# Graph network kernel: of 25 gathered columns per chunk, ScalarE copies two and VectorE one, from finished addresses

## The chip, the cores and the metric

The kernel runs on one core of a Trainium2 chip. The metric is the device time in microseconds of one execution, as the median of several runs; the range of the runs stands beside it. A profile is one further execution, with its own time.

## The reference

Two layers of edge-conditioned message passing on a graph with 12500 nodes of 96 features and 400000 edges of 32 features, sorted by destination:

```python
def _egnn_conv(x, src, dst, edge_attr, W_msg, W_edge, W_root, b):
    msg = x[src] @ W_msg + edge_attr @ W_edge
    agg = jax.ops.segment_max(msg, dst, num_segments=x.shape[0])
    agg = jnp.where(jnp.isneginf(agg), 0.0, agg)
    return agg + x @ W_root + b

h = jnp.maximum(_layernorm(x, axis=-1), 0.0)
c1 = leaky_relu(_egnn_conv(h, src, dst, edge_attr, W1_msg, W1_edge, W1_root, b1))
c2 = leaky_relu(_egnn_conv(c1, src, dst, edge_attr, W2_msg, W2_edge, W2_root, b2))
return x + c2
```

Everything is float32. `src` and `dst` are int32.

## The kernel before

Each of the 128 partitions holds 3125 consecutive edges, and a chunk is 25 columns of edges, one edge per partition in each column. A layer has 125 chunks, in a ring of three slots; the loops run over 41 rounds of three chunks, and two chunks are left. Three node passes lie around the two edge passes: the normalisation, which also fills the table of `x @ W_msg` rows in DRAM (`msg_table`) and the transposed features in SBUF (`feat_t`, 96 partitions by 12500 nodes); the pass between the layers, which fills both anew; and the last one.

In an edge pass the five engines work on a chunk like this:

- POOL issues one indirect DMA for each of 24 columns (L386). It fetches the row of `msg_table` of 128 source nodes into `rows`. It waits for the ids of the chunk and, for the slot, for PE's last use of it three chunks before.
- The 25th column isn't gathered by DMA. ScalarE loads 32 node numbers from `picks` into registers (L702), works out an address for each in one register instruction (L704), and copies that node's column of `feat_t` into a column of `pick_t` (L705), 128 copies a chunk. PE multiplies `pick_t` by `W_msg` itself (L548).
- PE turns the edge features (L520, into `turn_a` and `turn_b`, from where ScalarE copies them to `attr_t`, L724 to L727), multiplies them by `W_edge` (L540), and adds the gathered rows by a matmul with the identity (L543), four columns to a PSUM bank. In layer 0 it also counts edges per node with a matmul of one-hots (L507).
- VectorE runs the segmented maximum along the columns (L958), one instruction for each, and in layer 0 makes the one-hots (L935, L938).
- SP loads ids, picks and edge features, and stores the finished chunk (L280 to L294).

The order on each engine is that of the code: loops written out by hand, joined by semaphores. On ScalarE a chunk is half of the picks, `pen`, the three copies of `attr_t`, and the other half of the picks. The last chunk of a layer waits for its gathers group by group. After it a seam between partitions is mended, which POOL starts with a gather from the stored runs (L401).

Of the kernel before, what the change touches and what calls it, by code (L numbers as in the profile page):

```python
# [20 lines left out]

# [6 lines left out]
F32 = mybir.dt.float32  # L28
BF16 = mybir.dt.bfloat16
I32 = mybir.dt.int32  # L30
ACT = mybir.ActivationFunctionType
AX = mybir.AxisListType

P = 128
N, D = 12500, 96
# [10 lines left out]
GT = 5  # L46
# [16 lines left out]
PICKED = 1  # L63
TG = T - PICKED
BATCH = 32
# [18 lines left out]

def freed_columns(g):
# [7 lines left out]
assert P * EPP == E and CHUNKS * T == EPP and LEFT > 0 and len(BANK_OF) == NQ and T % 4 == 1 and P % BATCH == 0  # L93


def build(nc, x, src, dst, edge_attr, w_msg, w_edge, w_root, bias, out):
    with ExitStack() as ctx:  # L97
# [12 lines left out]

        msg_table = [nc.dram_tensor(f"msg_table{l}", (N, D), F32).ap() for l in range(2)]
# [9 lines left out]
        src_columns = src.rearrange("(p k t) -> k t p", p=P, t=T)  # L121
# [4 lines left out]

        ident = sb("ident", [P, P])
# [19 lines left out]
        x_in = rows[0:NP, :, :].rearrange("p c n -> p (c n)")[:, 0:NR * GT * D].rearrange("p (b n) -> p b n", b=NR)  # L147
        node_in = sb("node_in", [P, NR, GT * D])
        msg_out = sb("msg_out", [NP, NR, GT * D])

        feat_t = sb("feat_t", [D + 1, N])
        feat_by_tile = feat_t[:, :].rearrange("d (p n) -> d n p", n=NODES)
        picks = sb("picks", [1, RING, PICKED * P], I32)
        pick_t = sb("pick_t", [D, RING, PICKED * P])
# [42 lines left out]
        ones_made = sem("ones_made")  # L197
        hot_made, hist_done, hist_added = sem("hot_made"), sem("hist_done"), sem("hist_added")
# [17 lines left out]
        class EdgePhase:  # L216

            def __init__(s, name):
                s.attr_loaded, s.ids_loaded = sems(name + "_attr_loaded", RING), sems(name + "_ids_loaded", RING)
                s.picks_loaded, s.picked = sems(name + "_picks_loaded", RING), sem(name + "_picked")  # L220
# [17 lines left out]

        def gathered_by(ph, last, c, t):


            return ph.last_gathered[t // 4] if last and c == LAST else ph.gathered[c]
# [10 lines left out]
        edges = [EdgePhase("edge0"), EdgePhase("edge1")]  # L253
# [5 lines left out]
        def _(sp):  # L259
# [16 lines left out]
            def ids_loads(ph, i, c):  # L276

                k = RING * i + c
                wait_slot(sp, ph.gathered[c], 16 * TG * i)
                sp.dma_start(ids[:, c, :], src_chunks[:, k, :]).then_inc(ph.ids_loaded[c], 16)  # L280

                wait_slot(sp, ph.picked, k - RING + 1)
                with nc.allow_non_contiguous_dma(reason="one column of src on one partition"):
                    sp.dma_start(picks[:, c, :].rearrange("o (a p) -> o a p", p=P),
                                 src_columns[bass.ds(k, 1), TG:T, :]).then_inc(ph.picks_loaded[c], 16)

# [58 lines left out]
        def _(pool):  # L345
# [28 lines left out]
            def gather_edges(ph, table, tables_stored):  # L374
# [51 lines left out]

            gather_edges(edges[0], msg_table[0], norm.stored)
# [8 lines left out]
        def _(pe):  # L436
# [74 lines left out]
            def edge_pass(ph, layer):  # L511
                def step(i, slots=RING, last=False):
                    for c in range(slots):
                        k = RING * i + c

                        pe.wait_ge(ph.attr_loaded[c], 16 * (i + 1))
                        wait_slot(pe, ph.copied, 3 * k)
                        for g, (t, n) in enumerate(QUADS):
                            into = turn_a if g < 4 else turn_b
                            tr = pe.transpose(into[0:n * DE, (g % 4) * P:(g % 4 + 1) * P],  # L520
                                              attr[:, c, t * DE:(t + n) * DE], ident[:, :])
                            if g in (3, NQ - 1):
                                tr.then_inc(ph.turned, 1)
# [4 lines left out]
                        one_by_one = last and c == LAST  # L528
                        if not one_by_one:
                            pe.wait_ge(ph.gathered[c], 16 * TG * (i + 1))  # L530
                        for g, (t, n) in enumerate(QUADS):
                            if one_by_one and layer == 0 and g == HISTOGRAM_LAST:
                                histogram(k)
                            rest = max(0, min(n, TG - t))
# [7 lines left out]
                            if rest:  # L542
                                mm = pe.matmul(to[:, 0:rest * D], ident[:, :], rows[:, c, t * D:(t + rest) * D],  # L543
                                               start=False, stop=True)
                            for u in range(max(t, TG), t + n):
                                if u == TG:
                                    pe.wait_ge(ph.picked, k + 1)
                                mm = pe.matmul(to[:, (u - t) * D:(u - t + 1) * D],  # L548
                                               pick_t[:, c, (u - TG) * P:(u - TG + 1) * P], w_msgs[layer][:, :],
                                               start=False, stop=True)  # L550
                            mm.then_inc(ph.msg_ready, 1)

                step(0)
# [41 lines left out]
        def _(act):  # L595
            act.dma_start(w_msgs[0][:, :], w_msg[0]).then_inc(w_loaded, 16)

# [98 lines left out]

            ids_of = [act.alloc_register(f"pick{n}") for n in range(BATCH)]

            def pick(ph, c, first, last):

                for at in range(first, last, BATCH):
                    act.load(ids_of, picks[0:1, c, at:at + BATCH])  # L702
                    for n in range(BATCH):
                        node = act.snap(ids_of[n], min_val=0, max_val=N - 1)  # L704
                        ins = act.copy(pick_t[:, c, at + n:at + n + 1], feat_t[0:D, bass.ds(node, 1)])  # L705
                return ins

            def edge_pass(ph, turned, setup=None):
                def step(i, slots=RING):
                    for c in range(slots):  # L710
                        k = RING * i + c

                        wait_slot(act, ph.msg_ready, NQ * (k - RING + 1))
                        act.wait_ge(ph.picks_loaded[c], 16 * (i + 1))
                        apart(act)
                        pick(ph, c, 0, PICKED * P // 2)
                        if setup is not None and isinstance(k, int) and k == 0:
                            setup()
# [4 lines left out]
                        act.wait_ge(ph.turned, 2 * k + 1)  # L723
                        act.copy(attr_t[:, c, 0:4 * P], turn_a[:, 0:4 * P]).then_inc(ph.copied, 1)  # L724
                        act.wait_ge(ph.turned, 2 * k + 2)
                        act.copy(attr_t[:, c, 4 * P:(NQ - 1) * P], turn_b[:, 0:(NQ - 5) * P]).then_inc(ph.copied, 1)
                        act.copy(attr_t[0:DE, c, (NQ - 1) * P:NQ * P], turn_b[0:DE, (NQ - 5) * P:(NQ - 4) * P]  # L727
                                 ).then_inc(ph.copied, 1)
                        pick(ph, c, PICKED * P // 2, PICKED * P).then_inc(ph.picked, 1)

                act.wait_ge(turned, NT * NG)
                step(0)
                with act.Fori(1, FULL) as i:
                    step(i)
                step(FULL, LEFT)
# [13 lines left out]
        def _(dve):  # L749
# [124 lines left out]
            def prepare_edges():  # L874
                dve.memset(end_ids[:, :, :], ZERO)
# [48 lines left out]
            def edge_pass(ph, layer):  # L924
# [18 lines left out]
                def step(i, slots=RING, last=False):  # L943
                    for c in range(slots):
# [21 lines left out]

                step(0)
# [63 lines left out]
```

## Time and profile before

| | us |
|---|---|
| median of 3 runs | 7895.56 |
| range of the runs | 7894.23 to 7895.84 |
| the profiled execution's own time | 7905.36 |
| its span | 7903.6 |
| POOL busy | 5913.8 (75%) |
| ScalarE busy | 3685.2 (47%) |
| PE busy | 3542.4 (45%) |
| VectorE busy | 2892.3 (37%) |

[...]

### The profile page before, as it was taken

What the parts mean: (1) busy time and instruction counts of PE and PEld (TensorE: products, weight loads), DVE (VectorE), ACT (ScalarE), POOL (GpSimd) and SP (SyncE); (2) the same over time, 40 slices, a digit from 0 to 9 for tenths busy, and PEclk for the clock granted to TensorE, in tenths of its full rate; (3) what the DMA queues carried; (4) which work ended last, traced back from release to release, by engine and by line L of the source; (5) the groups of instructions that cost most, each with busy time, mean ns of one, the idle gap of its engine ahead of it and who ended that gap; (6) DMA issues with size and microseconds to landing.
All of it is one profiled execution on the core that took longest, in us unless ns stands there. A gap on an engine that the chain in (4) does not pass through costs nothing. (4 is left out here: it accounts for less than half of the span.)

```text
span 7903.6 us, 123956 instructions
## 1 busy us (share of the span) xinstructions
PE 3542.4 (45%) x12882; PEld 2268.6 (29%) x12882; DVE 2892.3 (37%) x7095; ACT 3685.2 (47%) x33142; POOL 5913.8 (75%) x6254
## 2 busy tenths in 40 slices
PE   5454444544445444444644344343433434343343
PEld 4333333333333333333532222222222222222223
DVE  5544444444444444444322222222222222222222
ACT  4444444444444444444344444444444444444441
POOL 6777777777777777777777777777777777777776
PEclk9666666666666666666666666666666666666665
DMA  3333333333333333333323333333333333333333
GB/s 106 96 99 92 97 93 97 96 94 98 93 97 92 97 99 93 97 92 97 85 81 97 92 98 92 96 92 97 99 92 96 92 97 96 93 98 92 96 90 103
DMA packets 359316, 750.36 MB, mean 95 GB/s; under 512 B 182440, under 2 KB 195196, under 8 KB 326716
## 3 DMA queue, kind: packets, MB, share of 16 engines
q0 software_dynamic: 198528, 305.34, 17.6%
q1 hardware_dynamic: 150448, 422.60, 15.3%
q10 hardware_dynamic: 9612, 16.35, 0.7%
q14 instruction: 714, 5.85, 0.2%
q8 instruction: 14, 0.23, 0.0%
HBM read 422.02 MB, written 321.80 MB: 94 GB/s over the span
## 5 line engine op out<-in xcount | busy, mean ns | idle before, releaser
L386 POOL DMA_INDIRECT rows<-msg_table,ids x6000 | 5686.0, 948 | 1855.4 <-issue 1842.0
L705 ACT COPY pick_t<-feat_t 96x1 f32 x32000 | 3310.9, 191 | 2171.5 <-issue 2171.5
L958 DVE SCALAR_TENSOR_TENSOR run<-run,pen,bank 128x96 f32<-128x96 f32 x6250 | 1968.2, 315 | 4737.7 <-PE bank L543 4383.5
L540 PE MATMUL bank<-w_blocks,attr_t 128*128 128x384 f32 (+1 forms) x3500 | 1691.8, 571 | 3305.0 <-DMA rows<-msg_table,ids 3223.3
L540 PEld LDWEIGHTS bank<-w_blocks,attr_t 128*128 128x128 f32 (+1 forms) x3500 | 768.9, 234 | 3950.3 <-issue 3522.6
L543 PE MATMUL bank<-rows,ident 128*128 128x384 f32 x3000 | 1457.9, 573 | 0.0
L724 ACT COPY attr_t<-turn_a 128x512 f32<-128x512 f32 x250 | 146.5, 586 | 1724.6 <-PE turn_a L520 1724.6
L543 PEld LDWEIGHTS bank<-rows,ident 128*128 128x128 f32 x3000 | 695.7, 232 | 556.6 <-issue 286.2
L507 PE MATMUL spare_bank<-hot 128*125 128x100 bf16 x3125 | 362.8, 308 | 885.2 <-DVE hot L938 885.2
L507 PEld LDWEIGHTS spare_bank<-hot 128*125 128x125 bf16 x3125 | 342.6, 228 | 921.1 <-DVE hot L938 920.7
L935 DVE TENSOR_TENSOR hot<-iota_bank,node_p 128x3125 bf16<-128x3125 f32 x125 | 426.6, 3413 | 10.4 <-issue 10.3
L938 DVE TENSOR_TENSOR hot<-iota_bank,node_j 128x2500 bf16<-128x2500 f32 x125 | 344.0, 2752 | 0.0
L418 POOL DMA_INDIRECT node_in<-run_rows,end_ids x200 | 193.5, 968 | 65.9 <-issue 54.3
L520 PE MATMUL turn_a<-ident,attr 128*128 128x128 f32 x1000 | 151.6, 273 | 1.1 <-ACT msg_out L648 0.7
L473 PE MATMUL bank<-w_root,feat_t 97*125 97x96 f32 x400 | 100.3, 436 | 78.4 <-DVE node_in L837 78.4
L520 PE MATMUL turn_b<-ident,attr 128*128 128x128 f32 x750 | 123.4, 274 | 0.0
L520 PEld LDWEIGHTS turn_a<-ident,attr 128*128 128x128 f32 x1000 | 118.8, 148 | 1.6 <-ACT msg_out L648 0.9
L473 PEld LDWEIGHTS bank<-w_root,feat_t 97*125 97x125 f32 x400 | 95.2, 325 | 82.8 <-DVE node_in L837 82.7
L548 PE MATMUL bank<-w_msg,pick_t 96*128 96x96 f32 x500 | 115.4, 312 | 0.0
L462 PE MATMUL bank<-w_msg,feat_t 96*125 96x96 f32 x400 | 98.8, 433 | 1.4 <-ACT feat_t L638 1.4
L837 DVE TENSOR_TENSOR node_in<-node_in,bank 125x480 f32<-125x480 f32 x40 | 26.2, 654 | 199.1 <-DMA node_in<-run_rows,end_ids 199.1
L462 PEld LDWEIGHTS bank<-w_msg,feat_t 96*125 96x125 f32 x400 | 95.6, 326 | 2.6 <-issue 2.1
(96 smaller groups left out, 751.2 us busy)
## 6 DMA issues: line engine op xcount, KB each, us to landing
run_rows<-run SPq DMA_DIRECT2D x248, 1200.0 KB, 4.5
attr<-in_edge_attr SPq DMA_DIRECT2D x250, 400.0 KB, 3.3
rows<-msg_table,ids POOLq DMA_INDIRECT x6000, 2.5
msg_table<-msg_out ACTq DMA_DIRECT2D x40, 234.4 KB
out<-msg_out ACTq DMA_DIRECT2D x20, 234.4 KB
rows<-in_x SPq DMA_DIRECT2D x20, 210.0 KB
msg_out<-in_x SPq DMA_DIRECT2D x20, 210.0 KB
ids<-in_src SPq DMA_DIRECT2D x250, 12.5 KB, 1.7
```

The costliest lines, as they stand in the source:

```text
L386: pool.indirect_dma_start(out=rows[:, c, t * D:(t + 1) * D], out_offset=None, in_=table, in_offset=bass.IndirectOffsetOnAxis(ap=ids[:, c, ...
L418: pool.indirect_dma_start(out=node_in[:, b, j * D:(j + 1) * D], out_offset=None, in_=run_rows, in_offset=bass.IndirectOffsetOnAxis(ap=end_ ...
L462: mm = pe.matmul(bank[b % 2][0:NP, j * D:(j + 1) * D], feat_by_tile[0:D, GT * q + j, :], w_msgs[layer][:, :], start=True, stop=True)
L473: mm = pe.matmul(to[0:NP, j * D:(j + 1) * D], feat_by_tile[:, GT * q + j, :], w_roots[layer][:, :], start=True, stop=True)
L507: mm = pe.matmul(spare_bank[0:NP, 0:NODES], hot_p[:, t, :], hot_j[:, t, :], start=(t == 0), stop=(t == T - 1))
L520: tr = pe.transpose(into[0:n * DE, (g % 4) * P:(g % 4 + 1) * P], attr[:, c, t * DE:(t + n) * DE], ident[:, :])
L540: pe.matmul(to, attr_t[0:n * DE, c, g * P:(g + 1) * P], w_blocks[layer][0:n * DE, 0:n * D], start=True, stop=False)
L543: mm = pe.matmul(to[:, 0:rest * D], ident[:, :], rows[:, c, t * D:(t + rest) * D], start=False, stop=True)
L705: ins = act.copy(pick_t[:, c, at + n:at + n + 1], feat_t[0:D, bass.ds(node, 1)])
L935: dve.tensor_tensor(hot_p, iota_bank[:, 0:NP].unsqueeze(1).to_broadcast([P, T, NP]), node_p[:, bass.ds(T * k, T)].unsqueeze(2).to_broadcas ...
L938: dve.tensor_tensor(hot_j, iota_bank[:, 0:NODES].unsqueeze(1).to_broadcast([P, T, NODES]), node_j[:, bass.ds(T * k, T)].unsqueeze(2).to_br ...
L958: dve.scalar_tensor_tensor(out=run[:, c, t * D:(t + 1) * D], in0=was, scalar=pen[:, c, t:t + 1], in1=bank[BANK_OF[g]][:, s * D:(s + 1) * D ...
```

## The change

POOL gathers 22 columns in most chunks, and 23 in every third chunk of layer 0. The remaining ones are copied from `feat_t`: the last two columns by ScalarE in each chunk, and the one before them by VectorE, where it isn't gathered. The node numbers are turned into byte addresses once, on VectorE, after the normalisation (from `src`, loaded into a part of `rows` that is free then), stored in DRAM as `pick_table`, and loaded a chunk at a time, four columns side by side on one partition. Both engines load them 8 at a time, two batches ahead of the copies that use them, and the loaded word is the address itself. On PE, the transposes of the edge features stand one chunk ahead, and with them ScalarE's copies of `attr_t`. The scratch for POOL's DMA descriptors is 8192 bytes of a partition. [...]

```diff
-PICKED = 1
-TG = T - PICKED
-BATCH = 32
+POOL_COLUMNS = [[22, 22, 23], [22, 22, 22]]
+WORDS = 2
+FROM = T - 2 * WORDS
+DVE_WORD, ACT_WORD = range(WORDS)
+SCRATCH = 8192
+LOADED = 8
...
+def halves(tg, word):
+    return [h for h in range(2) if FROM + 2 * word + h >= tg]
...
+        def pick(engine, copy, c, word, which):
+            def loaded(h, at):
+                addresses = [engine.alloc_register(f"address{next(serial)}") for _ in range(LOADED)]
+                engine.load(addresses, picks_by_column[0:1, c, 2 * word + h, at:at + LOADED])
+                return [engine.snap(a, donate=True, min_val=feat_at, max_val=feat_at + 4 * (N - 1),
+                                    guaranteed_mod_val=0, out_of_modulus=4) for a in addresses]
+
+            batches = [(h, at) for h in which for at in range(0, P, LOADED)]
+            ready = [loaded(*batches[0]), loaded(*batches[1])]
+            for b, (h, at) in enumerate(batches):
+                for n, address in enumerate(ready.pop(0)):
+                    to = (2 * word + h) * P + at + n
+                    ins = copy(pick_t[:, c, to:to + 1], feat_bytes[:, bass.ds(address - feat_at, 4)].bitcast(F32))
+                if b + 2 < len(batches):
+                    ready.append(loaded(*batches[b + 2]))
+            return ins
...
+            sp.wait_ge(addresses_made, 1)
+            sp.dma_start(pick_table, pick_addresses[:, :]).then_inc(table_stored, 16)
+            sp.wait_ge(table_stored, 16)
...
-                        for t in range(TG):
+                        for t in range(ph.tg[c]):
                             pool.indirect_dma_start(
...
+            pool.wait_ge(addresses_made, 1)
             gather_edges(edges[0], msg_table[0], norm.stored)
...
+                        if not (last and c == LAST):
+                            turn_attr(*((i, c + 1) if c + 1 < RING else (i + 1, 0)))
...
             act.dma_start(w_msgs[0][:, :], w_msg[0]).then_inc(w_loaded, 16)
+            act.dma_start(src_i, src_rows).then_inc(src_loaded, 16)
...
+                        if ph.by_act[c]:
+                            wait_slot(act, ph.msg_ready, NQ * (k - RING + 1))
+                            act.wait_ge(ph.picks_loaded[c], 16 * (i + 1))
+                            apart(act)
+                            pick(act, act.copy, c, ACT_WORD, halves(ph.tg[c], ACT_WORD)).then_inc(ph.picked_by_act, 1)
+                        if not (last and c == LAST):
+                            attr_out(k + 1, (c + 1) % RING)
...
+                dve.wait_ge(src_loaded, 16)
+                dve.tensor_scalar(pick_addresses[:, :].rearrange("p (k t) -> p k t", t=2 * WORDS),
+                                  src_i.rearrange("p (k t) -> p k t", t=T)[:, :, FROM:T], 4.0, float(feat_at),
+                                  ALU.mult, ALU.add).then_inc(addresses_made, 1)
...
+                            if t == 0 and ph.by_dve[c]:
+                                dve.wait_ge(ph.picks_loaded[c], 16 * (i + 1))
+                                apart(dve)
+                                which = halves(ph.tg[c], DVE_WORD)
+                                pick(dve, dve.tensor_copy, c, DVE_WORD, which).then_inc(ph.picked_by_dve, 1)
```

ScalarE before, in the middle of a chunk of layer 0: the end of the first half of the picks, the copies between, and the start of the second half (ISA is the register instruction of L704).

```order
L705 COPY pick_t<-feat_t 96x1
L721 COPY pen<-penalty 128x25
L724 COPY attr_t<-turn_a 128x512
L726 COPY attr_t<-turn_b 128x256
L727 COPY attr_t<-turn_b 32x128
L702 TENSOR_LOAD picks
L704 ISA
L705 COPY pick_t<-feat_t 96x1
```

ScalarE now, from the last load of a chunk's picks to the first copies of the next chunk's:

```order
L276 TENSOR_LOAD picks
L285 COPY pick_t<-feat_t 96x1 x16
L772 COPY attr_t<-turn_a 128x512
L774 COPY attr_t<-turn_b 128x256
L775 COPY attr_t<-turn_b 32x128
L783 COPY pen<-penalty 128x25
L276 TENSOR_LOAD picks x2
L285 COPY pick_t<-feat_t 96x1 x8
```

Each copy has lost its register instruction, the picks of a chunk stand in one piece of 32 loads and 256 copies, and the copies of `attr_t` behind it are those of the next chunk.

VectorE before, between two chunks of layer 0 (inside the loop): the histogram's sum, the one-hots of the next chunk, and the first of its maxima.

```order
L964 TENSOR_TENSOR hist<-hist,spare_bank 125x100
L947 REGISTER_ALU
L935 ISA
L935 TENSOR_TENSOR hot<-iota_bank,node_p 128x3125
L938 REGISTER_ALU
L938 TENSOR_TENSOR hot<-iota_bank,node_j 128x2500
L955 ISA
L958 SCALAR_TENSOR_TENSOR run<-run,pen,bank 128x96
```

VectorE now, at the same place:

```order
L1040 TENSOR_TENSOR hist<-hist,spare_bank 125x100
L1017 REGISTER_ALU
L1005 ISA
L1005 TENSOR_TENSOR hot<-iota_bank,node_p 128x3125
L1008 REGISTER_ALU
L1008 TENSOR_TENSOR hot<-iota_bank,node_j 128x2500
L276 TENSOR_LOAD picks x2
L285 COPY pick_t<-feat_t 96x1 x8
```

Sixteen loads and 128 copies now stand between the one-hots and the first of the maxima (L1034).

## Rows read from the trace of the kernel before

**Rows 1.** Groups by line, engine, operation: busy us, mean ns; idle before.
```profile
L386 POOL DMA_INDIRECT rows<-msg_table,ids x6000 | 5686.0, 948 | 1855.4 <-issue 1842.0 <-DMA msg_table<-msg_out 13.5
L705 ACT COPY pick_t<-feat_t 96x1 f32 x32000 | 3310.9, 191 | 2171.5 <-issue 2171.5
L958 DVE SCALAR_TENSOR_TENSOR run<-run,pen,bank 128x96 f32<-128x96 f32 x6250 | 1968.2, 315 | 4737.7 <-PE bank L543 4383.5 <-ACT pen L721 147.7 <-DVE run L958 0.7
L540 PE MATMUL bank<-w_blocks,attr_t 128*128 128x384 f32 (+1 forms) x3500 | 1691.8, 571 | 3305.0 <-DMA rows<-msg_table,ids 3223.3 <-issue 80.1 <-ACT attr_t L727 1.5
```

**Rows 2.** Timeline of POOL: start us, us, instruction, [idle before].
```profile
4000.33 0.94 POOL L386 DMA_INDIRECT rows<-msg_table,ids  x1 [13.46 <-DMA msg_table<-msg_out]
...
7750.77 0.94 POOL L386 DMA_INDIRECT rows<-msg_table,ids  x1 [0.30 <-issue]
```

**Rows 3.** ScalarE's sequencer, lines L702 and L704: ns min/median/max.
```profile
L702 ACTq TENSOR_LOAD <-picks x1000: 1938/1961/3443, 93.6 to 7740.6; - x167
...
L704 ACTq FUSED_REGOPS  x32000: 44/44/56, 95.8 to 7745.6; - x199
```

**Rows 4.** Timeline of ScalarE in layer 0.
```profile
3005.68 3.27 ACT L705 COPY pick_t<-feat_t 96x1 f32 x32 [1.89 <-issue]
3008.95 0.21 ACT L721 COPY pen<-penalty 128x25 f32 x1
3017.28 0.59 ACT L724 COPY attr_t<-turn_a 128x512 f32<-128x512 f32 x1 [8.11 <-PE turn_a L520]
3017.76 0.38 ACT L726 COPY attr_t<-turn_b 128x256 f32<-128x256 f32 x1
3018.02 0.25 ACT L727 COPY attr_t<-turn_b 32x128 f32<-32x128 f32 x1
3019.92 3.27 ACT L705 COPY pick_t<-feat_t 96x1 f32 x32 [1.65 <-issue]
...
3064.04 1.08 ACT L705 COPY pick_t<-feat_t 96x1 f32 x10 [4.94 <-issue]
```

**Rows 5.** Timeline of VectorE, one chunk of layer 0.
```profile
3010.99 7.32 DVE L958 SCALAR_TENSOR_TENSOR run<-run,pen,bank 128x96 f32<-128x96 f32 x21 [1.12 <-PE bank L543]
...
3018.40 3.42 DVE L935 TENSOR_TENSOR hot<-iota_bank,node_p 128x3125 bf16<-128x3125 f32 x1
3021.73 2.75 DVE L938 TENSOR_TENSOR hot<-iota_bank,node_j 128x2500 bf16<-128x2500 f32 x1
```

**Rows 6.** Timeline of VectorE while the edges are prepared.
```profile
90.05 3.42 DVE L886 TENSOR_TENSOR penalty<-run 128x3124 f32<-128x3124 f32 x1
93.38 1.84 DVE L888 TENSOR_SCALAR run<-run,edge_f 128x3125 f32<-128x3125 f32 x1
...
109.26 0.15 DVE L903 TENSOR_TENSOR seam<-edge_f 128x1 f32<-128x1 f32 x1
109.32 0.15 DVE L904 TENSOR_TENSOR seam<-edge_f 128x1 f32<-128x1 f32 x1
...
110.61 0.16 DVE L914 TENSOR_TENSOR seam<-seam 128x1 f32<-128x1 f32 x1
110.80 0.15 DVE L915 CAST seam_ids<-seam 128x1 int32<-128x1 f32 x1
```

**Rows 7.** Timeline of POOL in the same stretch.
```profile
91.12 4.22 POOL L386 DMA_INDIRECT rows<-msg_table,ids  x1 [0.30 <-issue]
...
110.28 0.95 POOL L386 DMA_INDIRECT rows<-msg_table,ids  x1 [0.30 <-issue]
```

**Rows 8.** DMA issues: engine, count, KB each, median us to landing.
```profile
picks<-in_src SPq DMA_DIRECT2D x250, 0.5 KB, 2.1
```

**Rows 9.** Timeline of VectorE at the end of layer 1.
```profile
7728.40 7.66 DVE L958 SCALAR_TENSOR_TENSOR run<-run,pen,bank 128x96 f32<-128x96 f32 x21 [0.59 <-PE bank L543]
...
7754.96 1.78 DVE L958 SCALAR_TENSOR_TENSOR run<-run,pen,bank 128x96 f32<-128x96 f32 x5 [2.33 <-PE bank L543]
```

**Rows 10.** First 240 us: us, busy (x) by engine, PE's clock, DMA share, GB/s.
```profile
0.00:240.00 240.00, 128.31 (x573) 106.51 (x573) 139.53 (x432) 111.59 (x738) 153.78 (x168) 0.86 0.37 106
```

More of the change, by code:

```diff
@@ L82, in wait_slot, with turns @@
         engine.wait_ge(semaphore, count)
+def halves(tg, word):
+    return [h for h in range(2) if FROM + 2 * word + h >= tg]
+def turns(columns, i, c):
+    each = [int(n > 0) for n in columns]
+    return sum(each) * i + sum(each[:c + 1])
 def freed_columns(g):
@@ L124, in build @@
         run_chunks = by_chunk(run_rows[0:E, :])
+        feat_at = -(-nc.sbuf_base // 32) * 32
+        feat_t = sb("feat_t", [D + 1, N])
+        feat_bytes = feat_t[0:D, :].bitcast(U8)
         ident = sb("ident", [P, P])
@@ L147, in build @@
         x_in = rows[0:NP, :, :].rearrange("p c n -> p (c n)")[:, 0:NR * GT * D].rearrange("p (b n) -> p b n", b=NR)
+        src_i = rows[:, :, :].rearrange("p c n -> p (c n)")[:, NR * GT * D:NR * GT * D + EPP].bitcast(I32)
         node_in = sb("node_in", [P, NR, GT * D])
         msg_out = sb("msg_out", [NP, NR, GT * D])
-        feat_t = sb("feat_t", [D + 1, N])
         feat_by_tile = feat_t[:, :].rearrange("d (p n) -> d n p", n=NODES)
-        picks = sb("picks", [1, RING, PICKED * P], I32)
-        pick_t = sb("pick_t", [D, RING, PICKED * P])
+        pick_addresses = sb("pick_addresses", [P, CHUNKS * 2 * WORDS], I32)
+        picks = sb("picks", [1, RING, P * 2 * WORDS], I32)
+        picks_by_column = picks[:, :, :].rearrange("o c (t p) -> o c t p", t=2 * WORDS)
+        pick_t = sb("pick_t", [D, RING, 2 * WORDS * P])
         end_ids = sb("end_ids", [P, NR, GT], I32)
@@ L278, in ids_loads @@
                 k = RING * i + c
-                wait_slot(sp, ph.gathered[c], 16 * TG * i)
+                wait_slot(sp, ph.gathered[c], 16 * ph.tg[c] * i)
                 sp.dma_start(ids[:, c, :], src_chunks[:, k, :]).then_inc(ph.ids_loaded[c], 16)
[L282 to L285, printed above, removed]
+                if ph.by_act[c]:
+                    wait_slot(sp, ph.picked_by_act, turns(ph.by_act, i - 1, c))
+                    apart(sp)
+                if ph.by_dve[c]:
+                    wait_slot(sp, ph.picked_by_dve, turns(ph.by_dve, i - 1, c))
+                    apart(sp)
+                with nc.allow_non_contiguous_dma(reason="the addresses of a column onto one partition"):
+                    sp.dma_start(picks[:, c, :].rearrange("o (t p) -> o t p", t=2 * WORDS),
+                                 pick_table[:, bass.ds(2 * WORDS * k, 2 * WORDS)].rearrange("p t -> t p")).then_inc(ph.picks_loaded[c], 16)
             def attr_loads(ph, i, c):
@@ L511, in edge_pass, with turn_attr @@
             def edge_pass(ph, layer):
+                def turn_attr(i, c):
+                    k = RING * i + c
+                    pe.wait_ge(ph.attr_loaded[c], 16 * (i + 1))
+                    wait_slot(pe, ph.copied, 3 * k)
+                    for g, (t, n) in enumerate(QUADS):
+                        into = turn_a if g < 4 else turn_b
+                        tr = pe.transpose(into[0:n * DE, (g % 4) * P:(g % 4 + 1) * P],
+                                          attr[:, c, t * DE:(t + n) * DE], ident[:, :])
+                        if g in (3, NQ - 1):
+                            tr.then_inc(ph.turned, 1)
                 def step(i, slots=RING, last=False):
@@ L543, in step @@
                                 mm = pe.matmul(to[:, 0:rest * D], ident[:, :], rows[:, c, t * D:(t + rest) * D],
[L544 to L547, printed above, removed]
+                                               start=False, stop=(t + n <= tg))
+                            for u in range(max(t, tg), t + n):
+                                if u == max(tg, FROM + 2 * ACT_WORD):
+                                    pe.wait_ge(ph.picked_by_act, turns(ph.by_act, i, c))
+                                if u == tg and ph.by_dve[c]:
+                                    pe.wait_ge(ph.picked_by_dve, turns(ph.by_dve, i, c))
                                 mm = pe.matmul(to[:, (u - t) * D:(u - t + 1) * D],
-                                               pick_t[:, c, (u - TG) * P:(u - TG + 1) * P], w_msgs[layer][:, :],
-                                               start=False, stop=True)
+                                               pick_t[:, c, (u - FROM) * P:(u - FROM + 1) * P], w_msgs[layer][:, :],
+                                               start=False, stop=(u == t + n - 1))
                             mm.then_inc(ph.msg_ready, 1)
+                turn_attr(0, 0)
                 step(0)
@@ L695, in fin_pass @@
                     step(it)
[L697 to L706, printed above, removed]
@@ L708, in edge_pass, with attr_out, step @@
-            def edge_pass(ph, turned, setup=None):
-                def step(i, slots=RING):
+            def edge_pass(ph, turned, setup=None):
+                def attr_out(k, c):
+                    wait_slot(act, ph.msg_ready, NQ * (k - RING + 1))
+                    act.wait_ge(ph.turned, 2 * k + 1)
+                    act.copy(attr_t[:, c, 0:4 * P], turn_a[:, 0:4 * P]).then_inc(ph.copied, 1)
+                    act.wait_ge(ph.turned, 2 * k + 2)
+                    act.copy(attr_t[:, c, 4 * P:(NQ - 1) * P], turn_b[:, 0:(NQ - 5) * P]).then_inc(ph.copied, 1)
+                    act.copy(attr_t[0:DE, c, (NQ - 1) * P:NQ * P], turn_b[0:DE, (NQ - 5) * P:(NQ - 4) * P]
+                             ).then_inc(ph.copied, 1)
+                def step(i, slots=RING, last=False):
@@ L721, in step @@
                         act.copy(pen[:, c, :], penalty[:, bass.ds(T * k, T)]).then_inc(ph.pen_ready, 1)
[L723 to L728, printed above, removed]
@@ L731, in edge_pass @@
                 act.wait_ge(turned, NT * NG)
+                if setup is not None:
+                    setup()
+                attr_out(0, 0)
                 step(0)
@@ L734, in edge_pass @@
                     step(i)
-                step(FULL, LEFT)
+                step(FULL, LEFT, last=True)
             norm_pass()
@@ L965, in step @@
                                               ).then_inc(hist_added, 1)
+                dve.wait_ge((norm if layer == 0 else mid).copied, NT * NG)
                 step(0)
```

42 lines of the change are left out of this document (19 added, 23 removed).

## The prediction

> **What bounds the kernel now.** I read the groups by line first [rows 1]. The 6000 indirect gathers of POOL (L386) are busy 5686.0 us and idle 1855.4 us, nearly all of it put down to issue. PE's L540 sat idle 3223.3 us for the DMA of just these gathers, and VectorE's L958 waited 4383.5 us for PE. So POOL sets the pace, PE waits for it and VectorE for PE. POOL's timeline says how evenly [rows 2]: a gather takes 0.95 us, and the next starts 0.30 us after its end. In layer 1 the first gather starts at 4000.33 and the last at 7750.77: 2999 steps in 3750.44 us, 1.2506 us each. A chunk of 24 gathers is 30.0 us, and there is no gap between chunks. A gather less is 1.25 us less, as long as nobody else needs more than POOL for a chunk.
>
> The second question is thus how full ScalarE and VectorE are. On ScalarE's sequencer a load of 32 registers takes 1961 ns and the register instruction ahead of each copy (L704) 44 ns [rows 3]. In the timeline [rows 4] 32 copies stand in 3.27 us, one of them 0.191 us long [rows 1], so a copy starts every (3.27 - 0.19) / 31 = 0.099 us; then the engine idles some 1.9 us for the next load. Four such batches, the copies of attr_t (0.59, 0.38 and 0.25 us) and of pen (0.21) are some 22 of 30 us. VectorE starts a maximum every (7.32 - 0.32) / 20 = 0.35 us, so spends 25 x 0.35 = 8.8 us on those of a chunk, and, in layer 0, 3.4 + 2.8 us on the one-hots [rows 5].
>
> **Gathers removed.** Layer 0 goes from 24 columns in each chunk to 22, 22, 23: 42 x 22 + 42 x 22 + 41 x 23 = 2791 gathers, layer 1 to 125 x 22 = 2750. 6000 - 5541 = 459 gathers of 1.2506 us are 574 us. POOL then needs 27.5 us for a chunk of layer 1 and 67 x 1.2506 / 3 = 27.9 us on average in layer 0. These are the limits that the other engines must keep.
>
> **ScalarE: 256 copies in place of 128.** The register instruction goes, since the loaded word is the finished address. The step of 0.099 us holds 0.044 us of it, so 0.055 us is left for a copy, if the engine can follow; bounds are 0.055 and 0.099. The load of 8 registers has no row. By the load of 32 it is between 0 (hidden) and 1.96 us (all of it fixed); in proportion it is 0.49 us, the value nearest to the row's content. How much of it stops the engine? Loads now stand two batches ahead of their use, so the engine has copies queued when the sequencer goes into a load. Rows 4 show such cover: after the copies of attr_t, which take over a microsecond, the first pick follows after 1.65 us of idling instead of 1.89, so the load began while they ran. I take half of 0.49, between full cover and none: a batch is 8 x 0.055 + 0.245 = 0.685 us, 32 of them 21.9 us. Beside them stand 1.2 + 0.2 us for attr_t and pen, and 3 us in three chunks for the loop's jump back (4.94 us of idling ahead of 3064.04, against 1.89): 1 us. Together 24.3 us, under 27.5. Both ends: 256 x 0.055 + 2.4 = 16.5 us, and 256 x 0.099 + 32 x 1.96 + 2.4 = 90 us.
>
> **VectorE: 128 copies in 209 of 250 chunks.** One-column operations of VectorE start 0.07 us apart when they don't wait [rows 6]: 128 x 0.07 = 9 us. Its loads have no row at all; I take them as on ScalarE, half of 0.49 us: 16 x 0.25 = 4 us, so 13 us a pick; bounds 9 us and 9 + 16 x 1.96 = 40 us. Layer 1: 13 + 8.8 = 21.8 us under 27.5. Layer 0: (3 x (8.8 + 6.2) + 2 x 13) / 3 = 23.7 us under 27.9. Both layers bear a pick of up to 18.7 us. What is queued behind the pick on VectorE is its own chunk's maxima, and PE waits for those to free the banks; the ring of three chunks lets POOL run on meanwhile, so this costs nothing while the sum fits.
>
> **Moved and added, at nothing.** The transposes of attr go one chunk ahead on PE, with their copies on ScalarE; PE idles 3223.3 / 250 = 12.9 us a chunk in its wait for gathers, and that is the cover. The products of two more picked columns on PE (L548) lie in it too. The DMA of addresses moves 512 words instead of 128; it lands after 2.1 us now [rows 8], up to four times that then, and has more than a chunk of time. On SP it stands behind two waits for the chunk three earlier, and ahead of the attr load and the store of that same chunk; both are long done by then. If that cover went, POOL would wait for ids.
>
> **Ends and start.** The last chunk of a layer is not hidden. VectorE now ends the maxima of chunk 123 at 7736.06, 15.7 us before the last gather's end at 7751.71, and those of chunk 124 at 7756.74, 5.0 us after it [rows 9]. With 22 gathers in between, the first becomes 13.2 us before; a pick of 13 us and 8.8 us of maxima end 8.6 us after: +4 us, and in layer 0, with the 6.2 us of one-hots behind the pick, +10. The src load at the start is 1.6 MB, at 106 GB/s 15 us if it delayed all else; the DMA engines are 0.37 busy there [rows 10], so I take 2 us, bounds 0 and 15. POOL's new wait for the addresses ends before the wait for the tables does.
>
> **Sum.** The profiled execution took 7905.4 us (span 7903.6), 9.8 over the median of the runs. 7905.4 - 574 + 14 + 2 = 7347; less 9.8 it is 7338, and I say 7340. Its own range is 7315 to 7400, by the bounds of ends, start and a pick between 9 and 18 us.
>
> **Rival on the other side: the loads stop ScalarE.** If the sequencer stands still for each load and the eight copies queue for only their own time, a batch is 0.44 + 0.49 = 0.93 us, and ScalarE 32 x 0.93 + 2.4 = 32.2 us a chunk. POOL then waits for ScalarE by way of PE, and a chunk is 2.2 us longer than the 30.0 of now: 7896 + 250 x 2.2 = 8446 us. It decides from 0.42 us a load that the copies don't hide. For it: rows 3 show the load as one piece of 1.96 us on the sequencer, with nothing issued meanwhile. Against it: all loads seen are followed at once by an instruction that needs their result, so they can't tell waiting for the value from waiting for the load. [...] No row here has a load of fewer than 32 registers.
>
> **Rival: ScalarE binds in between.** The copies stay at 0.099 us, since the engine and not the register instruction sets that step, and a little of the loads shows: 256 x 0.099 + 2.4 = 27.8 us with all loads hidden, 29 us with 0.04 us of each. At 29 us it is 250 x (29 - 27.7) = 325 us over the forecast: 7665. The rows allow it; against it speaks the step from L726 to L727 [rows 4]: 0.26 us, of which 256 elements are 0.21 (0.59 - 0.38, the difference that 256 elements make between L724 and L726), so 0.05 us is left as the engine's fixed step.
>
> **Rival: VectorE's copies stop POOL.** A gather at 91.12 took 4.22 us instead of 0.95 while VectorE ran long SBUF operations (L886, L888), so these do stop POOL's work [rows 6, 7]. The copies from feat_t to pick_t are of that kind. Price: a gather touched twice by a step of 0.07 us is 0.14 longer; picks cover 13 / 27.5 of layer 1 and two thirds of that in layer 0, 39% of 5541 gathers: 303 us, 7643. Against it: the gather at 110.28 took 0.95 us with five one-column operations under it, at 0.19 us spacing [rows 6, 7]. [...]
>
> **Chances.** Forecast 61%, ScalarE in between 14%, POOL stopped 8%, loads stop ScalarE 15%, a balance near no change 2%. The range must leave out the 15% at 8446 and the upper part of the two middle cases: 7310 to 7750. A time within 0.2% (16 us) can't be told from no change. Faster 0.83, same 0.02, slower 0.15.
>
> **What would show it.** Right: POOL's timeline still in steps of 1.25 us without gaps between chunks, L606 of PE still waiting for the DMA of rows, ScalarE's batches of eight under 0.8 us, VectorE's pick under 18 us. Wrong: gaps of POOL between chunks with PE waiting for pick_t; loads of 8 registers near 0.5 us and the engine idle through them; gathers longer than 0.95 us under VectorE's picks.

## The result, and the profile after

The changed kernel takes 7678.51 us (median of 4 runs, 7676.1 to 7689.35) where the kernel before takes 7894.9 (4 runs, 7892.23 to 7895.84): a ratio of 0.973, 95% interval 0.9717 to 0.9742. That is 216 us less; the forecast was 555 less. The profiled execution has a span of 7674.8 us, so 228.8 less than that of the kernel before, whose profiled execution was itself 10 us over its median.

First the page of the changed kernel: busy time by engine, and, from its part on the chain that ended last, the shares by engine and the head of the groups by line.

```profile
PE 3937.7 (51%) x13800; PEld 2628.7 (34%) x13800; DVE 4772.7 (62%) x33848; ACT 6533.6 (85%) x65142; POOL 5470.7 (71%) x5795
...
ACT 61%; issue 13%; ACTq 9%; POOL 6%; DVE 6%; PE 3%; DVEq 1%; DMA 1%; POOLq 0%; SPq 0%
```

ScalarE is now busy 85% of the span and, with its sequencer (ACTq), holds 70% of the chain. The groups by line (busy us, mean ns of one | idle time before, and what ended it) stand against [rows 1]; the last one is PE's product that consumes the picked columns.

```profile
L285 ACT COPY pick_t<-feat_t 96x1 f32 x64000 | 6212.1, 187 | 698.8 <-issue 650.7 <-PE bank L609 14.2 <-PE bank L616 1.2
L445 POOL DMA_INDIRECT rows<-msg_table,ids x5541 | 5240.4, 946 | 1956.9 <-issue 1675.5 <-PE bank L616 267.1 <-DMA msg_table<-msg_out 13.9
L1034 DVE SCALAR_TENSOR_TENSOR run<-run,pen,bank 128x96 f32<-128x96 f32 x6250 | 1965.4, 314 | 995.2 <-PE bank L616 512.4 <-PE bank L609 275.2
L285 DVE COPY pick_t<-feat_t 96x1 f32 x26752 | 1905.5, 141 | 1452.4 <-issue 1444.6
L606 PE MATMUL bank<-w_blocks,attr_t 128*128 128x384 f32 (+1 forms) x3500 | 1849.4, 619 | 2063.6 <-DVE run L1034 1640.7 <-DMA rows<-msg_table,ids 391.9 <-issue 30.9
...
L616 PE MATMUL bank<-w_msg,pick_t 96*128 96x96 f32 x1418 | 354.0, 352 | 503.1 <-ACT pick_t L285 503.1
```

PE waited 3223.3 us for gathered rows before; now it is 391.9. In their place PE waits for ScalarE's pick (503.1 us at L616) and for VectorE to free banks (1640.7 us at L606), and POOL waits 267.1 us for the slots that PE's L616 gives free. POOL's timeline (start us, us, instruction, idle before) shows where: at the starts of chunks, and once for long, ahead of the gather that joins the chunks' ends (L460).

```profile
3007.88 0.94 POOL L445 DMA_INDIRECT rows<-msg_table,ids  x1 [0.30 <-issue]
3010.91 0.94 POOL L445 DMA_INDIRECT rows<-msg_table,ids  x1 [2.08 <-PE bank L616]
3012.16 0.94 POOL L445 DMA_INDIRECT rows<-msg_table,ids  x1 [0.30 <-issue]
...
3037.11 0.94 POOL L445 DMA_INDIRECT rows<-msg_table,ids  x1 [0.30 <-issue]
3040.28 0.94 POOL L445 DMA_INDIRECT rows<-msg_table,ids  x1 [2.22 <-PE bank L616]
...
7469.48 0.94 POOL L445 DMA_INDIRECT rows<-msg_table,ids  x1 [0.30 <-issue]
7529.02 0.94 POOL L460 DMA_INDIRECT seam_rows<-run_rows,seam_ids  x1 [58.60 <-DMA run_rows<-run]
```

Inside a chunk the steps are 1.25 us, as in [rows 2]. But POOL ends layer 1 at 7470.4 and then waits 58.6 us for the other engines (64.2 in layer 0; the kernel before waited 8.3 in layer 0 and 7.8 in layer 1). ScalarE's timeline, in the middle of layer 0 (to 3036.23) and at the end of layer 1, stands against [rows 4]:

```profile
3009.10 0.21 ACT L783 COPY pen<-penalty 128x25 f32 x1
3009.22 4.82 ACT L285 COPY pick_t<-feat_t 96x1 f32 x48
3015.18 0.84 ACT L285 COPY pick_t<-feat_t 96x1 f32 x8 [1.14 <-issue]
3016.68 6.92 ACT L285 COPY pick_t<-feat_t 96x1 f32 x72 [0.66 <-issue]
3023.80 10.72 ACT L285 COPY pick_t<-feat_t 96x1 f32 x112 [0.20 <-issue]
3034.74 1.58 ACT L285 COPY pick_t<-feat_t 96x1 f32 x16 [0.21 <-issue]
3036.23 0.57 ACT L772 COPY attr_t<-turn_a 128x512 f32<-128x512 f32 x1
...
7502.77 20.89 ACT L285 COPY pick_t<-feat_t 96x1 f32 x216 [0.86 <-issue]
```

The pick of 256 copies runs from 3009.22 to 3036.32, 27.1 us, of which 2.2 are idle, and the next chunk follows at once. Eight copies in 0.84 us, one of them 0.187 long, are (0.84 - 0.187) / 7 = 0.093 us apart; 112 copies in one piece are (10.72 - 0.187) / 111 = 0.095 us apart, 0.76 us for eight. In layer 1 ScalarE's last copy ends at 7523.66; the chunk's last maxima and the store lie between that and 7529.02. So the layer ends when ScalarE does.

Two of the gaps are long: 1.14 and 0.66 us of idling. The register loads on ScalarE's sequencer (ns min/median/max; first the loads of 3012.3 to 3017, then of 3017 to 3037, then all) and the DMA over the same stretches (us, busy (x) of PE, PE's weight loads, VectorE, ScalarE, POOL, PE's clock, DMA share, GB/s) show them:

```profile
L276 ACTq TENSOR_LOAD <-picks x5: 536/596/1764, 3011.8 to 3016.9; - x5
...
L276 ACTq TENSOR_LOAD <-picks x25: 535/542/548, 3016.9 to 3036.3; - x25
...
L276 ACTq TENSOR_LOAD <-picks x8000: 534/543/3127, 122.2 to 7521.5; - x196
```

```profile
3012.30:3017.00 4.70, 0.00 (x0) 0.00 (x0) 4.70 (x3) 2.90 (x30) 3.63 (x4) 0.76 0.93 340
3017.00:3037.00 20.00, 14.55 (x49) 9.27 (x50) 15.53 (x146) 19.59 (x201) 15.08 (x16) 0.67 0.20 42
```

The 1.2 MB store of a finished chunk is issued at 3012.36. While it moves, the DMA engines are 0.93 busy and loads of 8 registers take up to 1764 ns; after it, all 25 take 0.54 us. Over the kernel 698 of the 8000 loads are more than 60 ns above the median; together they are 592 us longer than so many median ones, 2.4 us a chunk. These 698 are called stretched loads below.

**Where the 228.8 us of span are.** From a layer's first gather to the gather of L460, layer 0 went from 3771.7 to 3650.8 us and layer 1 from 3759.2 to 3640.2: 239.9 less. The rest is 11.1 longer: 4.9 ahead of the layers, 4.4 between them and 1.7 behind. The forecast had 560 less within the layers and 2 more at the start. So 320 of the 329 us that are missing were lost within the layers.

### The profile page after: what moved, and what is told of

Read it like the earlier page. It is cut to its first block, busy times and chain, and to the rows that moved or that the text cites. A ratio compares the mean times of both kernels' runs of the same rounds, so it can differ in the third digit from the quotient of the medians.

```text
span 7674.8 us, 163386 instructions
## 1 busy us (share of the span) xinstructions
PE 3937.7 (51%) x13800; PEld 2628.7 (34%) x13800; DVE 4772.7 (62%) x33848; ACT 6533.6 (85%) x65142; POOL 5470.7 (71%) x5795
## 4 chain that ended last, share of the span: by engine, by line
ACT 61%; issue 13%; ACTq 9%; POOL 6%; DVE 6%; PE 3%; DVEq 1%; DMA 1%; POOLq 0%; SPq 0%
ACT pick_t L285 59%; ACTq L276 9%; POOL rows L445 4%; DVE pick_t L285 3%; POOL node_in L477 2%; DVE run L1034 2%; ACT attr_t L772 1%; DVEq L276 1%; PE bank L606 1%; DVE hot L1008 1%; PE bank L609 1%; PE bank L522 1%; ACT attr_t L774 0%; ACT attr_t L775 0%; PE bank L616 0%
## 5 line engine op out<-in xcount | busy, mean ns | idle before, releaser
L285 ACT COPY pick_t<-feat_t 96x1 f32 x64000 | 6212.1, 187 | 698.8 <-issue 650.7
L445 POOL DMA_INDIRECT rows<-msg_table,ids x5541 | 5240.4, 946 | 1956.9 <-issue 1675.5
L606 PE MATMUL bank<-w_blocks,attr_t 128*128 128x384 f32 (+1 forms) x3500 | 1849.4, 619 | 2063.6 <-DVE run L1034 1640.7
L285 DVE COPY pick_t<-feat_t 96x1 f32 x26752 | 1905.5, 141 | 1452.4 <-issue 1444.6
L1034 DVE SCALAR_TENSOR_TENSOR run<-run,pen,bank 128x96 f32<-128x96 f32 x6250 | 1965.4, 314 | 995.2 <-PE bank L616 512.4
L606 PEld LDWEIGHTS bank<-w_blocks,attr_t 128*128 128x128 f32 (+1 forms) x3500 | 822.6, 256 | 2629.1 <-DVE run L1034 1789.4
L609 PE MATMUL bank<-rows,ident 128*128 128x384 f32 (+2 forms) x3000 | 1425.7, 564 | 0.0
L616 PE MATMUL bank<-w_msg,pick_t 96*128 96x96 f32 x1418 | 354.0, 352 | 503.1 <-ACT pick_t L285 503.1
L616 PEld LDWEIGHTS bank<-w_msg,pick_t 96*128 96x128 f32 x1418 | 282.4, 243 | 573.3 <-ACT pick_t L285 541.7
L579 PE MATMUL turn_a<-ident,attr 128*128 128x128 f32 x1000 | 205.9, 344 | 2.5 <-ACT attr_t L775 1.4
L783 ACT COPY pen<-penalty 128x25 f32 (+1 forms) x250 | 52.2, 209 | 85.4 <-DVE run L1034 82.1
```

The lines of the kernel that those rows point to most:

```text
L285: ins = copy(pick_t[:, c, to:to + 1], feat_bytes[:, bass.ds(address - feat_at, 4)].bitcast(F32))
L445: pool.indirect_dma_start(out=rows[:, c, t * D:(t + 1) * D], out_offset=None, in_=table, in_offset=bass.IndirectOffsetOnAxis(ap=ids[:, c, ...
L606: pe.matmul(to, attr_t[0:n * DE, c, g * P:(g + 1) * P], w_blocks[layer][0:n * DE, 0:n * D], start=True, stop=False)
L616: mm = pe.matmul(to[:, (u - t) * D:(u - t + 1) * D], pick_t[:, c, (u - FROM) * P:(u - FROM + 1) * P], w_msgs[layer][:, :], start=False, st ...
L1034: dve.scalar_tensor_tensor(out=run[:, c, t * D:(t + 1) * D], in0=was, scalar=pen[:, c, t:t + 1], in1=bank[BANK_OF[g]][:, s * D:(s + 1) * D ...
```

## Experiments

Theory 1: ScalarE's pick sets a chunk's length. Theory 2, its rival: VectorE's added column does, by way of the banks that its maxima free late. All ratios are against the kernel before on the same chip, with a 95% interval; its median there was 7893.58 to 7908.42, so ratios and not times are compared, and where a measured time is held against an expected one, the ratio is put on the 7894.9 above. Where a mean per chunk is given, it runs on ScalarE from the copy of `pen` of a layer's chunk 20 to that of its chunk 110 (counted from 0), as the trace has them: 28.93 us in layer 0 and 29.31 in layer 1 for the changed kernel. Edits that add lines move the line numbers by a few.

**ScalarE copies less.** The last 8 of ScalarE's 32 batches, loads and copies, are left out (`pick_t` is zeroed once at the start); POOL and VectorE keep all their work.

```
             batches = [(h, at) for h in which for at in range(0, P, LOADED)]
+            if word == ACT_WORD:
+                batches = batches[:24]
```

> ScalarE leaves out the last 64 of its 256 copies in each chunk (the columns stay zero); all else is the changed kernel. Theory 1, ScalarE's picks set the chunk (28.9 and 29.3 us in the two layers): its chunk falls by 8 batches of 0.77 us to some 23 us, POOL's 27.5 and 27.9 us decide, and the time is 7340 to 7380 us. Theory 2, VectorE's picks with the maxima and the one-hots behind them set it (PE waits 1641 us for VectorE): 7660 to 7690 us, as the changed kernel.

Measured: 7366.92 us, ratio 0.9314 (0.9299 to 0.933), which on the 7894.9 above is 7353. With ScalarE relieved, the forecast's time is nearly there. POOL's waits (engine, tile and line, releaser: us, times, longest) of this kernel:

```profile
POOL seam_rows L462 <- issue: 40.9, 2, 24.8
...
POOL rows L447 <- PE bank L618: 18.0, 59, 0.3
```

No gather waits longer than 0.3 us for a slot, POOL ends a layer 16 to 25 us ahead of the seam, not 60, and a chunk takes 27.93 us in layer 0 and 27.50 in layer 1, POOL's two limits. Theory 1 holds.

**VectorE copies less.** The same edit for VectorE (`if word == DVE_WORD: batches = batches[:8]`), half of its loads and copies.

> VectorE leaves out half of its 128 copies in each chunk where it picks; ScalarE does all of its own. Theory 1 (ScalarE): 7650 to 7690 us, no real gain. Theory 2 (VectorE): 7 us less in 209 chunks, down to POOL's limit, 7340 to 7450 us.

Measured: 7703.38 us, ratio 0.974 (0.9724 to 0.9756), no gain over 0.973. Theory 2 falls. What PE waits for, in the groups by line (L608 and L618 are the L606 and L616 of above):

```profile
L608 PE MATMUL bank<-w_blocks,attr_t 128*128 128x384 f32 (+1 forms) x3500 | 1760.0, 593 | 864.8 <-DVE run L1037 473.9 <-DMA rows<-msg_table,ids 359.5 <-issue 31.4
...
L618 PE MATMUL bank<-w_msg,pick_t 96*128 96x96 f32 x1418 | 438.2, 408 | 1880.6 <-ACT pick_t L287 1880.6
```

PE's wait for VectorE fell from 1640.7 to 473.9 us, and its wait for ScalarE rose from 503.1 to 1880.6. The 1640.7 us were thus no sign of a bound; VectorE only used time that ScalarE left.

**Nothing for VectorE, 23 columns for POOL.** ScalarE keeps its two columns a chunk.

```
-POOL_COLUMNS = [[22, 22, 23], [22, 22, 22]]
+POOL_COLUMNS = [[23, 23, 23], [23, 23, 23]]
```

> POOL gathers 23 columns in every chunk, ScalarE copies its two, VectorE none. POOL needs 23 x 1.25 = 28.8 us a chunk. Theory 1: ScalarE still needs 28.9 to 29.3 us, 7640 to 7690 us: VectorE's column was worth nothing. Theory 2: POOL decides, 6000 - 5750 = 250 gathers less than before, 7580 to 7600 us.

Measured: 7666.97 us, ratio 0.9693 (0.9677 to 0.9709). POOL gathers 209 columns more than in the changed kernel, and the time is still slightly less. A chunk takes 29.23 us in layer 0 (changed kernel: 28.93) and 28.75 in layer 1 (29.31). In layer 1 that is POOL's pace of 23 gathers, and POOL waits only 7.9 us at the end of the layer: there ScalarE keeps up, with 0.7 us a chunk of idling under stretched loads in place of 2.3. VectorE's column, as the change deals it, is worth nothing.

**Addresses alone.** All chunks keep 24 columns on POOL and one on ScalarE; only the loading by 8 and the finished addresses are left of the change.

```
+POOL_COLUMNS = [[24, 24, 24], [24, 24, 24]]
```

> The addresses alone: POOL gathers 24 columns as before the change, ScalarE copies one from finished addresses, 8 at a time, VectorE none. POOL's 30.0 us a chunk decide by every theory: 7885 to 7915 us. Anything faster would mean that the address work alone had been on the path.

Measured: 7918.05 us, ratio 1.0013 (1.0004 to 1.0023), on the 7894.9 above 7905. POOL sets the pace as before, and a faster pick on ScalarE brings nothing; the moved DMA and transposes cost at most some 18 us in all.

**Node numbers and the register instruction back**, on both engines, with everything else of the change in place.

```
-                return [engine.snap(a, donate=True, min_val=feat_at, max_val=feat_at + 4 * (N - 1),
-                                    guaranteed_mod_val=0, out_of_modulus=4) for a in addresses]
+                return [engine.snap(a, donate=True, min_val=0, max_val=N - 1) for a in addresses]
...
-                    ins = copy(pick_t[:, c, to:to + 1], feat_bytes[:, bass.ds(address - feat_at, 4)].bitcast(F32))
+                    ins = copy(pick_t[:, c, to:to + 1], feat_t[0:D, bass.ds(address, 1)])
...
-                                  src_i.rearrange("p (k t) -> p k t", t=T)[:, :, FROM:T], 4.0, float(feat_at),
+                                  src_i.rearrange("p (k t) -> p k t", t=T)[:, :, FROM:T], 1.0, 0.0,
```

> The finished addresses undone: the table holds node numbers, and each copy has a register instruction ahead of it again, on both engines; the split of columns and the loads of 8 stay. If the sequencer sets ScalarE's pace: 8 x (27 + 44) ns and a load of 543 ns are 1.11 us a batch in place of 0.77, 11 us more a chunk, some 10300 us. If the engine's own step of 0.093 us a copy sets it and hides all else: 7660 to 7700 us.

Measured: 12092.47 us, ratio 1.5321 (1.5296 to 1.5347); the direction was expected, the size was not. ScalarE's timeline of this kernel:

```profile
3013.10 0.84 ACT L284 COPY pick_t<-feat_t 96x1 f32 x8 [0.47 <-issue]
3014.41 0.84 ACT L284 COPY pick_t<-feat_t 96x1 f32 x8 [0.47 <-issue]
```

A batch is 1.31 us: 0.84 of copies and 0.47 of idling in every load of 0.545 us (median). The eight copies with their register instructions hold the sequencer for 1.31 - 0.545 = 0.77 us, 0.096 each where 0.027 + 0.044 = 0.071 had been expected, so it cannot run ahead of the engine, and the engine has nothing queued when the load comes. Eight copies are still 0.84 us long: the register instruction does not change the engine's own step of 0.093.

**No loads ahead.** Each batch is loaded right before its own copies, not two batches earlier.

```
-            ready = [loaded(*batches[0]), loaded(*batches[1])]
             for b, (h, at) in enumerate(batches):
-                for n, address in enumerate(ready.pop(0)):
+                for n, address in enumerate(loaded(h, at)):
...
-                if b + 2 < len(batches):
-                    ready.append(loaded(*batches[b + 2]))
```

> Each batch of 8 addresses is loaded right before its copies, not two batches ahead. If a load holds the sequencer wherever it stands, and the cover is the queue of issued copies: 7650 to 7720 us, no change. If the two batches ahead are what hides the load (it runs on while copies are issued, and only its user waits): each of 32 loads shows some 0.3 to 0.5 us, 10 to 17 us more a chunk, 10000 to 12000 us.

Measured: 7631.41 us, ratio 0.9669 (0.9653 to 0.9686): not slower but slightly faster. ScalarE still copies without a gap through its loads:

```profile
3016.44 6.02 ACT L284 COPY pick_t<-feat_t 96x1 f32 x64
```

That is eight batches, 0.0925 us a copy. What hides a load is the queue of copies already issued to the engine, not the order by two batches. Inside a chunk both orders let a load and eight copies take turns; they differ at its start, which now has one load ahead of the first copy in place of two. ScalarE idles 0.21 us there, where it idled 0.43 (layer 0) and 0.50 (layer 1). The gain, 0.6% or some 0.2 us a chunk, is of that size; that all of it comes from there is not shown.

**Every chunk stored twice**, the second time to another table in DRAM, which nobody reads.

```
+                sp.dma_start(again_chunks[edges.index(ph)][:, RING * i + c, first * D:last * D], run[:, c, first * D:last * D]
+                             ).then_inc(ph.stored[c], 16)
```

> Each finished chunk is stored a second time, to a table that nobody reads. 698 of ScalarE's 8000 loads take up to 3.1 us in place of 0.54, 592 us in all, and in the trace they follow the store of a chunk. If the store stretches them: some 1.5 to 2.4 us more a chunk, 8050 to 8300 us, and twice as much excess in the loads. If something else does (the load of the next addresses, the load of attr): 7660 to 7720 us.

Measured: 8281.94 us, ratio 1.0495 (1.0477 to 1.0512). ScalarE's stretched loads went from 698 to 1118 and their excess from 592 to 1202 us, counted as above; the median load stays.

```profile
L278 ACTq TENSOR_LOAD <-picks x8000: 534/543/2965, 122.0 to 8127.8; - x196
```

So it is the store that stretches the loads; whether another transfer of that size would do it too was not run. The trace shows that they reach the time: a chunk grew from 28.93 to 31.58 us in layer 0 and from 29.31 to 31.49 in layer 1, and ScalarE's idling under stretched loads from 2.0 to 4.5 and from 2.3 to 4.4, which is nearly all of it.

**Loads of 4 registers** (`LOADED = 4`), twice as many.

> Loads of 4 addresses in place of 8. A load of 32 takes 1961 ns and one of 8 543 ns, so 70 ns and 59 ns a register: 4 take 307 ns. ScalarE's sequencer then needs 4 x 27 + 307 = 415 ns for 4 copies, 26.6 us a chunk in place of 24.5: +2 us a chunk, 8150 to 8250 us, if the sequencer sets the pace. If the engine's step of 0.093 us does: 64 x 0.371 = 23.7 us as now, and the time stays within 7660 to 7720 us.

Measured: 8605.09 us, ratio 1.0906 (1.0888 to 1.0925). The loads cost what was expected (307 ns), but the time grew by some 3.7 us a chunk, not by 2. The loads, and ScalarE's timeline:

```profile
L276 ACTq TENSOR_LOAD <-picks x16000: 302/308/2218, 122.7 to 8437.6; - x198
```

```profile
3014.38 15.79 ACT L285 COPY pick_t<-feat_t 96x1 f32 x143 [0.20 <-issue]
```

Copies are now (15.79 - 0.187) / 142 = 0.110 us apart, without gaps long enough to be shown. Four of them are 0.44 us, of which the load is 0.308; the sequencer gets a copy out in 0.033 us, not in the 0.027 that the expectation took over from loads of 8. Two loads of 4 (0.616) cost more than one of 8 (0.543), and it is the sequencer that sets the pace.

**Less for ScalarE and VectorE, more for POOL.** If ScalarE needs 29.1 us for two columns, a third chunk with only one of them lets it keep up with POOL.

```
+POOL_COLUMNS = [[22, 22, 24], [22, 22, 24]]
```

> In both layers POOL gathers 22, 22 and 24 columns; in the third chunk ScalarE copies one column and VectorE none. POOL needs 68 x 1.25 / 3 = 28.3 us a chunk, ScalarE (29.1 + 29.1 + 16.8) / 3 = 25 us. Theory 1 (ScalarE sets the changed kernel): POOL decides again, 336 gathers less than before, and the ends of the layers shrink from 60 to some 15 us: 7480 to 7520 us, faster than the changed kernel though POOL gathers more. Theory 2 (VectorE): as the changed kernel or slower, 7640 to 7700 us.

Measured: 7521.45 us, ratio 0.951 (0.9497 to 0.9524). On the 7894.9 above that is 7508. POOL does 123 gathers more than in the changed kernel, and the time is 2% less. The two engines that change places, in the groups by line:

```profile
L606 PE MATMUL bank<-w_blocks,attr_t 128*128 128x384 f32 (+1 forms) x3500 | 1714.5, 577 | 2587.0 <-DMA rows<-msg_table,ids 2433.2 <-DVE run L1034 98.1 <-issue 55.7
...
L616 PE MATMUL bank<-w_msg,pick_t 96*128 96x96 f32 x1172 | 215.0, 288 | 2.3 <-ACT pick_t L285 2.3
```

PE waits for the gathers again and no longer for ScalarE; a chunk is 28.36 us in both layers, and 68 x 1.2506 / 3 = 28.35.

**The best version**: in layer 1, where VectorE has no one-hots to make, it takes two columns in one chunk of three.

```
+POOL_COLUMNS = [[22, 22, 24], [21, 22, 24]]
```

> Layer 0 as 22, 22, 24; layer 1 as 21, 22, 24, with VectorE copying two columns of the first chunk and one of the second. POOL needs 28.3 and 27.9 us a chunk, ScalarE 25 us, VectorE in layer 1 (3 x 8.9 + 3 x 14.5) / 3 = 23.4 us. Theory 1: 378 gathers less than before, 7430 to 7470 us. Theory 2: no faster than 7640 us.

Measured: 7483.87 us, ratio 0.9461 (0.9448 to 0.9475), the fastest of all. On the 7894.9 above it is 7469, at the upper end of what was expected: POOL ends the layers 24.7 and 31.3 us ahead of the seam.

## Why the prediction was right or wrong

**What bounds, and the gathers removed: right as far as it went.** 5541 gathers at steps of 1.25 us; where nobody else is late (ScalarE relieved, or 22, 22, 24) a chunk takes what POOL's gathers take. The limits of 27.5 and 27.9 us were right too: 27.50 and 27.93 with ScalarE relieved.

**ScalarE: the step that failed.** The term was 32 x 0.685 + 1.4 + 1 = 24.3 us a chunk; in the changed kernel ScalarE needs 28.9 to 29.3 and so, and not POOL, sets the pace. Two parts of the term were mis-sized by about 2.4 us each:
- "A batch is 8 x 0.055 + 0.245" came to 0.76 us, so 32 x 0.075 = 2.4 more. Taking the 0.044 us of the register instruction off the step of 0.099 was wrong: the engine's own step is 0.093. And a load is not half hidden. It stops the sequencer for all of its 0.543 us (0.49 was forecast) and the engine for none of it as long as issued copies are queued (with no loads ahead, 64 copies in 6.02 us over eight loads). A batch is thus the longer of two: 8 x 0.093 = 0.744 us on the engine, or the load and eight issues on the sequencer, 0.76 us, so (0.76 - 0.543) / 8 = 0.027 an issue. Here the two are about equal. With the register instruction (1.31 us) and with loads of 4 (0.44 against 4 x 0.093 = 0.37) the sequencer's is the longer, and the time follows it.
- The loads stretched by the store, 2.4 us a chunk, were not in the sum. [Rows 3] had the sign of it: a maximum of 3443 ns beside a median of 1961.

With both, 24.3 + 2.4 + 2.4 = 29.1. Against a mean limit of 27.7 that is 1.4 us a chunk and 350 us in 250, where the layers lack 320. Neither part alone would have crossed POOL's limits: 24.3 + 2.4 = 26.7. The trace has the chunk as follows: in layer 0, 28.93 us are 24.8 of picks, 1.05 of `attr_t` and `pen`, 2.0 of idling under stretched loads and 1.1 of other idling; in layer 1, 29.31 are 24.8, 1.05, 2.3 and 1.2. The terms of 1.4 and 1 us were thus about right in sum.

**VectorE: right in sum, by two parts that were off.** The pick was to take 13 us, and the layers were to bear up to 18.7; from the first copy to the last its median is 12.9 in layer 0 and 15.1 in layer 1. Copies are closer than forecast (128 x 0.061 = 7.8 us in place of 9) and loads cost more than the 4 us forecast, so that the two errors cancel in part. The timeline of the changed kernel:

```profile
3020.12 0.57 DVE L285 COPY pick_t<-feat_t 96x1 f32 x8 [0.30 <-issue]
3021.00 0.57 DVE L285 COPY pick_t<-feat_t 96x1 f32 x8 [0.30 <-issue]
```

With 0.141 for one, the step is (0.57 - 0.141) / 7 = 0.061 us, and each load of 0.594 us (median) leaves the engine idle for 0.30.

**Moved and added at nothing: right within what can be told.** Addresses alone cost 0.0004 to 0.0023 of the time, 3 to 18 us.

**Ends and start: the right kind, too small.** The start grew by 4.9 us (2 forecast). Where POOL sets the pace again (22, 22, 24), POOL waits 23.5 and 15.7 us at the ends of the layers, 15 and 8 more than before; 10 and 4 were forecast, for another dealing. In the changed kernel itself the ends don't follow POOL at all. The 4.4 us between the layers were not forecast. The prediction's own range of 7315 to 7400 is wider than the bounds that it names, which give about 7328 to 7360.

**Rivals.** "ScalarE binds in between" is what happened: 7665 was its time, 7678.51 came out, at 29 us a chunk as it said, and for its first reason, a step that belongs to the engine. Its "little of the loads" is the stretched ones. That it came so near is in part luck: it had 256 x 0.099 = 25.3 us for the copies, where the picks take 24.8, and 1.3 for the loads, where idling under stretched ones is 2.0 to 2.3. (Its 256 x 0.099 + 2.4 is 27.7, not 27.8.) The argument against it took the fixed part of a 256-column copy for the step of a one-column copy [rows 4]; 0.05 us was derived, 0.093 measured. Why the step is so long is open.

"The loads stop ScalarE" had the sequencer right and the engine wrong: a load of 8 is 0.543 us, which would be over its point of decision of 0.42 if the copies did not hide it.

"VectorE's copies stop POOL" did not happen: a gather took 946 ns on average, 948 before [rows 1], with 26752 copies of VectorE beside them.

Of the signs that were named, steps of 1.25 us, batches under 0.8 us and a pick under 18 us on VectorE came as for "right"; the gaps of POOL between chunks, PE's wait for pick_t and L606 waiting for VectorE in place of rows came as for "wrong". A batch under 0.8 us was too weak a sign: at 0.76 the margin of 3.2 us against 27.5 is down to 0.8, and the stretched loads use up the rest.

## What to carry to other kernels

When work moves from the engine that binds to a second one, price the second one's new work by the whole chunk, and by both of its limits: what the engine itself needs and what its sequencer needs to issue it. Taking a side instruction away shortens only the limit on which it lies, and the other may stand just below: here a batch went from 1.31 to 0.76 us on the sequencer, and the engine needs 0.744. Price the longest instances of an instruction too, not the median alone: here 698 of 8000 loads cost as much as the wrong price of all batches. When the sum leaves a margin of about a tenth (here 3.2 of 27.5 us), deal less than it allows: here the version with fewer columns moved was the faster one.

## What the runs showed of the hardware

- A load of registers from SBUF on ScalarE is 308 ns for 4, 543 for 8 and 1961 for 32, so about 59 ns a register and 70 to 75 beside; on VectorE 341 ns for 4 and 594 for 8. It blocks the sequencer but not what is queued on the engine (64 copies in 6.02 us through eight loads).
- While a 1.2 MB store from SBUF to DRAM runs with the DMA engines 0.93 busy, loads of 8 registers take up to 1.8 us in the stretch shown, and 3.1 us at most over the kernel, in a load that began 0.7 us after a store's issue; a second store a chunk doubles ScalarE's excess, from 592 to 1202 us.
- A one-column copy between two SBUF tiles (96x1) has a step of 0.093 us on ScalarE and 0.061 on VectorE. To issue one with its address in a register costs ScalarE's sequencer 0.027 to 0.033 us; with a register instruction for each, 0.096.
